# Half a first tile, the first rows on VectorE, x later, scores ahead of degrees, new rows ahead of codes in two units, and a last quarter in two parts

## The diff under test

- The first tile of `adj` comes in two halves with a semaphore for the first (`first_piece`). VectorE centres and scales the first two slots of `h` itself, with GpSimd's power alone in between; it sets the running room before instead of after. One warm-up product less of each kind.
- Of `x`, slots 2 and 3 come behind the second tile, where slots 2 to 7 came; slots 4 to 7 come one round later, and so do the rest of `x`, the biases and the cell weights.
- TensorE writes the degrees to another bank, and VectorE takes the scores' two steps ahead of the degrees' four.
- In the loop over units, `new_rows(2)` and `new_rows(3)` are called ahead of the two `code_slot` calls that they followed.
- The last quarter of the result is multiplied, added and stored in two parts, the second from bank 0.

The last edit in the diff stands alike in every engine's part. `general_layers` runs only for inputs with negative or long rows.

```diff
--- before.py
+++ after.py
...
 WIE, WHE, GAT, WHN = (n * G for n in range(4))
-WARM = 7
+WARM = 6
...
-        x_loaded = [sem(f"x_loaded{c}") for c in range(3)]
+        x_loaded = [sem(f"x_loaded{c}") for c in range(4)]
...
             return (Q, 3, 3, 1)[b]
+        PIECES = [(q, slice(0, BC)) for q in range(Q - 1)] + [(Q - 1, slice(0, 2)), (Q - 1, slice(2, BC))]
+
+        def out_bank(q, j):
+
+            return 0 if (q == Q - 1 and j >= 2) else Q + q
+
+        def quarter(t, q):
+
+            return t[:, q * (S // Q):(q + 1) * (S // Q), :].rearrange("p (h j) f -> p h j f", h=2)
+
...
             sp.dma_start(xs[:, 0:2, :], x[:, 0:2, :]).then_inc(x_loaded[0], 16)
+            sp.dma_start(tiles[:, 0:TW // 2], adj[:, 0:TW // 2]).then_inc(first_piece, 16)
             for u in range(RING):
-                sp.dma_start(tiles[:, u * TW:(u + 1) * TW], adj[:, u * TW:(u + 1) * TW]).then_inc(tile_loaded[u], 16)
+                cols = slice(u * TW if u else TW // 2, (u + 1) * TW)
+                sp.dma_start(tiles[:, cols], adj[:, cols]).then_inc(tile_loaded[u], 16)
                 if u == 1:
-                    sp.dma_start(xs[:, 2:8, :], x[:, 2:8, :]).then_inc(x_loaded[1], 16)
+                    sp.dma_start(xs[:, 2:4, :], x[:, 2:4, :]).then_inc(x_loaded[1], 16)
...
                 load_tile(1, u)
+                if u == 1:
+                    sp.dma_start(xs[:, 4:8, :], x[:, 4:8, :]).then_inc(x_loaded[3], 16)
+            for u in range(RING):
+                load_tile(2, u)
...
             for u, (rows, at, b) in enumerate(((slice(0, F), 0, bie), (slice(0, F), 3, bhe), (slice(F, P), 0, bin_), (slice(F, P), 3, bhn))):
-                load_tile(2, u)
+                load_tile(3, u)
...
             for u, (at, w) in enumerate(((WIE, wie), (WHE, whe), (WHN, whn))):
-                load_tile(3, u)
+                load_tile(4, u)
...
                     sp.dma_start(cell_w[rows, at:at + G], w).then_inc(cell_w_loaded, 16)
-            load_tile(3, 3)
+            load_tile(4, 3)
...
                 sp.dma_start(dst, src).then_inc(cell_w_loaded, 16)
-            with sp.Fori(4, S // 2) as it:
+            with sp.Fori(5, S // 2) as it:
...
                         sp.dma_start(HD[b % 2][rows, c, :], HT[c * F:(c + 1) * F, chunk(b)]).then_inc(states_loaded[b % 2], 16)
-            for q in range(Q):
-                part = slice(q * (S // Q), (q + 1) * (S // Q))
-                sp.wait_ge(final, q + 1)
-                sp.dma_start(out[:, part, :], xs[:, part, :]).then_inc(stored, 16)
+            for n, (q, js) in enumerate(PIECES):
+                sp.wait_ge(final, n + 1)
+                sp.dma_start(quarter(out, q)[:, :, js, :], quarter(xs, q)[:, :, js, :]).then_inc(stored, 16)
...
                 pool.tensor_tensor(rs, mean_var[:, 0:2, 1], c_eps, ALU.add).then_inc(rstd_step, 1)
-                pool.wait_ge(rstd_step, it * 4 + 1)
+                pool.wait_ge(rstd_step, it * 4 - 2)
                 pool.tensor_tensor(rs, rs, c_half, ALU.pow).then_inc(rstd_step, 1)
-                pool.wait_ge(rstd_step, it * 4 + 2)
+                pool.wait_ge(rstd_step, it * 4 - 1)
                 pool.tensor_tensor(nm, mean_var[:, 0:2, 0], rs, ALU.mult).then_inc(rstd_step, 1)
-                pool.wait_ge(rstd_step, it * 4 + 3)
+                pool.wait_ge(rstd_step, it * 4)
...
                     pool.tensor_tensor(low_b[:, k, :], rest[:, k, :], rest_top[:, k, :], ALU.subtract).then_inc(staged, 1)
-            factors(0)
+            pool.wait_ge(first_var, 1)
+            pool.tensor_tensor(rs_nm[:, 0, :], rs_nm[:, 0, :], c_half, ALU.pow).then_inc(rstd_step, 1)
...
             def normed_x(it):
-                act.wait_ge(rstd_step, it * 4 + 4)
+                act.wait_ge(rstd_step, it * 4 + 1)
...
                     k, half = divmod(u, 2)
+                    if it == 0 and u == 0:
+                        act.wait_ge(first_piece, 16)
...
                         normed_x(it + 1)
-            normed_x(0)
...
                     if half == own_of(slot):
-                        dve.wait_ge(tile_loaded[u], it * 16 + 16)
+                        if it == 0 and u == 0:
+                            dve.wait_ge(first_piece, 16)
+                        else:
+                            dve.wait_ge(tile_loaded[u], it * 16 + 16)
...
                             dve.wait_ge(x_loaded[1], 16)
+                        if it == 1:
+                            dve.wait_ge(x_loaded[3], 16)
...
                         dve.wait_ge(prep, it * 4 + 6)
-                        dve.wait_ge(rstd_step, it * 4 + 4)
+                        dve.wait_ge(rstd_step, it * 4 + 1)
...
                         dve.wait_ge(own_marked, 2)
+            dve.memset(room_pairs, LANE * 257).then_inc(room_clear, 1)
+            dve.memset(done_mark[:, :], 0.0)
...
             dve.wait_ge(prep, 2)
-            dve.memset(done_mark[:, :], 0.0)
             aggregate()
-            dve.memset(room_pairs, LANE * 257).then_inc(room_clear, 1)
+            dve.wait_ge(prep, 4)
+            dve.tensor_scalar(rs_nm[:, 0, :], mean_var[:, 0:2, 1], EPS, None, ALU.add).then_inc(first_var, 1)
+            for b in range(2):
+                dve.tensor_scalar(h[:, b, :], xs[:, b, :], mean_var[:, b, 0:1], 0.0, ALU.subtract, ALU.max).then_inc(first_h, 1)
+            dve.wait_ge(rstd_step, 1)
+            dve.wait_ge(first_h, 2)
+            for b in range(2):
+                dve.tensor_scalar(h[:, b, :], h[:, b, :], rs_nm[:, 0, b:b + 1], None, ALU.mult).then_inc(h_ready, 1)
...
                                   -float(UNIT * FLAG), ALU.mult, ALU.add).then_inc(weighed_v, 1)
-            dve.wait_ge(degrees, 1)
-            link(dve.tensor_copy(deg, ps[:, 3, BANK // 2:BANK // 2 + S]), flag_step)
-            link(dve.tensor_tensor(npos, deg, nz_d, ALU.add), flag_step)
-            dve.tensor_scalar(no_edge, npos, 0.5, NEG_INF, ALU.is_lt, ALU.mult).then_inc(flag_step, 1)
-            dve.tensor_scalar(n_zero, npos, -1.0, float(N), ALU.mult, ALU.add).then_inc(flag_step, 1)
...
             link(dve.scalar_tensor_tensor(out=ep, in0=mx, scalar=ALPHA, in1=mx, op0=ALU.mult, op1=ALU.max), att)
+            dve.wait_ge(degrees, 1)
+            link(dve.tensor_copy(deg, ps[:, Q + 1, 0:S]), flag_step)
+            link(dve.tensor_tensor(npos, deg, nz_d, ALU.add), flag_step)
+            dve.tensor_scalar(no_edge, npos, 0.5, NEG_INF, ALU.is_lt, ALU.mult).then_inc(flag_step, 1)
+            dve.tensor_scalar(n_zero, npos, -1.0, float(N), ALU.mult, ALU.add).then_inc(flag_step, 1)
...
                 if u + 1 < UNITS:
-                    new_rows(u + 1)
+                    if u not in (1, 2):
+                        new_rows(u + 1)
...
                     weigh(8 * u + 11)
+                if u < 2:
+                    new_rows(u + 2)
...
             dve.wait_ge(bias_added, 1)
-            for q in range(Q):
-                dve.wait_ge(projected, q + 1)
-                xq = xs[:, q * (S // Q):(q + 1) * (S // Q), :].rearrange("p (h j) f -> p h j f", h=2)
-                dve.tensor_tensor(xq, ps[:, Q + q, :].rearrange("p (j h f) -> p h j f", j=BC, h=2), xq, ALU.add)\
+            for n, (q, js) in enumerate(PIECES):
+                dve.wait_ge(projected, n + 1)
+                xq = quarter(xs, q)[:, :, js, :]
+                dve.tensor_tensor(xq, ps[:, out_bank(q, js.start), :].rearrange("p (j h f) -> p h j f", j=BC, h=2)[:, :, js, :], xq, ALU.add)\
...
                     pe.wait_ge(h_ready, slot + 1)
-                pe.wait_ge(tile_loaded[u], 16 * (n // RING) + 16)
+                if n:
+                    pe.wait_ge(tile_loaded[u], 16 * (n // RING) + 16)
+                else:
+                    pe.wait_ge(first_piece, 16)
...
                 for q in (2 * half, 2 * half + 1):
+                    if n == 0 and q == 1:
+                        pe.wait_ge(tile_loaded[0], 16)
...
             pe.wait_ge(counted, 1)
+            pe.wait_ge(moved_y, 2)
             for s in range(S):
-                last = mm(ps[:, 3, BANK // 2 + s:BANK // 2 + s + 1], counts[:, s * P:(s + 1) * P], ones[:, 0:1], True, True)
+                last = mm(ps[:, Q + 1, s:s + 1], counts[:, s * P:(s + 1) * P], ones[:, 0:1], True, True)
...
             count_behind(4)
-            pe.wait_ge(moved_y, 2)
...
                     at = q * BANK + j * P
-                    last = mm(ps[:, Q + q, j * 2 * F:(j + 1) * 2 * F], WH[:, at:at + P], w1_s[:, :], True, True)
+                    last = mm(ps[:, out_bank(q, j), j * 2 * F:(j + 1) * 2 * F], WH[:, at:at + P], w1_s[:, :], True, True)
+                    if q == Q - 1 and j == 1:
+                        last.then_inc(projected, 1)
...
-                sp.wait_ge(fast_stored, 16 * Q)
+                sp.wait_ge(fast_stored, 16 * (Q + 1))
...
```

(12 more changed lines are left out.)

## The computation

```python
# layer 0
h = maximum(layernorm(x), 0)
A = adj - diag(diag(adj))
support = concat([(A > 0) @ h, (A < 0) @ h])
edge = gru_cell(support, h, w_ih_e, w_hh_e, ...)
hw = h @ W_gat
e_plus = leaky_relu(concat([(A > 0) @ hw, (A < 0) @ hw]) @ a_gat)
att = softmax(where(A > 0, e_plus, where(A < 0, e_minus, -9e15)), axis=1)
node = gru_cell(att * A @ hw, h, w_ih_n, w_hh_n, ...)
x = x + d[:, None] * edge + d[:, None] * node      # d = diag(adj)
# layer 1
h = maximum(layernorm(x), 0)
mask = adj != 0; rank = cumsum(mask, axis=1); deg = rank[:, -1:]
k = minimum(deg, 100); pos = rank - (deg - k)
w = mask * where(pos > 0, 0.5 ** (k - pos), 0)
x = x + w @ (h @ weight) + bias
```

## Baseline

| | |
|---|---|
| time, median of 3 runs | 343.53 us (343.29 to 345.15) |
| the profiled execution | 342.75 us, its span 340.8 us |
| TensorE (PE) busy | 329.3 us, 97% of the span |
| VectorE (DVE), ScalarE (ACT), GpSimd (POOL) busy | 77%, 76%, 44% |
| 14 to 200 us: PE busy | 185.61 of 186 us, at 347 GB/s of DMA |
| 200 to 222 us: PE busy | 20.44 of 22 us, DVE 18.97 |
| 222 to 262 us: PE busy | 37.29 of 40 us, DVE 38.49, ACT 37.80 |
| 262 to 332 us: PE busy | 70.00 of 70 us, DVE 61.06 |
| first adj tile: VectorE's own block at | 6.50 us, when the tile landed |
| third adj tile: the same at | 13.37 us, when the tile landed |
| scores' products end; DVE reads degrees; then scores | 202.91; 203.74; 204.37 us |
| first product with `pp` on PE | 207.31 us, after 0.31 us idle |
| last store: from issue to landing | 2.9 us in the median of four |

### One profiled run, no edit

The page is one execution under the profiler, slowest core; times in us unless marked ns, Lnnn a source line. Parts: engine busy times, 40 slices in busy tenths (PEclk is TensorE's granted clock), DMA queues, the critical chain, the costliest instruction groups (busy, mean ns, idle before and its releaser), DMA issues.

```text
span 340.8 us, 7239 instructions
## 1 busy us (share of the span) xinstructions
PE 329.3 (97%) x2691; PEld 175.9 (52%) x2691; DVE 263.3 (77%) x620; ACT 258.2 (76%) x259; POOL 148.9 (44%) x251
## 2 busy tenths in 40 slices
PE   6999999999999999999999999999899999999995
PEld 5444554445555445555445545654455555555554
DVE  3557668877667776767777878998999999999924
ACT  4667758876776767668576689899998989989900
POOL 5231221343243234224323100138696977978870
PEclk9999999999999999999999999999999999999999
DMA  7999999999999999999999502220020000000003
GB/s 267 389 413 398 369 345 417 363 368 348 353 356 356 344 347 344 343 359 353 344 355 338 209 2 62 64 63 2 1 63 2 0 2 3 0 3 2 0 4 129
DMA packets 13975, 72.26 MB, mean 212 GB/s; under 512 B 2992, under 2 KB 4208, under 8 KB 5744
## 3 DMA queue, kind: packets, MB, share of 16 engines
q1 hardware_dynamic: 13696, 71.69, 57.4%
q10 hardware_dynamic: 240, 0.07, 0.1%
HBM read 68.60 MB, written 1.05 MB: 204 GB/s over the span
## 4 chain that ended last, share of the span: by engine, by line
PE 76%; DVE 13%; ACT 3%; DMA 3%; issue 3%; SPq 1%; POOL 0%; DVEq 0%; ACTq 0%
PE ps L917 76%; DMA tiles<-in_adj 3%; DVE signs L729 3%; DVE signs L724 2%; ACT signs L417 1%; DVE r_t L786 1%; DVE r_t L784 1%; DVE signs L739 1%; DVE nn_t L774 1%; ACT counts L438 1%; DVE tiles L768 1%; DVE nn_t L798 0%; DVE r_t L788 0%; DVE h L739 0%; DVE signs L584 0%
## 5 line engine op out<-in xcount | busy, mean ns | idle before, releaser
L417 ACT ACTIVATE signs<-tiles 128x2048 fp8e4<-128x2048 f32 x64 | 121.9, 1905 | 44.7 <-DVE tiles L670 37.9
L917 PE MATMUL ps<-tiles,h 128*64 128x512 f32 x512 | 122.3, 592 | 1.6 <-DVE tiles L670 1.6
L917 PEld LDWEIGHTS ps<-tiles,h 128*64 128x64 f32 x512 | 42.4, 137 | 43.5 <-issue 36.1
L917 PE MATMUL ps<-signs,low_b 128*64 128x512 fp8e4 (+1 forms) x364 | 60.7, 379 | 0.0
L917 PE MATMUL ps<-signs,rest_f 128*64 128x512 fp8e4 (+1 forms) x364 | 60.7, 379 | 0.0
L333 POOL TENSOR_TENSOR rest_f<-h 128x64 f32<-128x64 f32 x32 | 15.3, 477 | 99.7 <-PE ps L917 84.9
L569 DVE TENSOR_SCALAR signs<-signs 128x1024 uint16<-128x1024 uint16 x61 | 25.8, 424 | 33.8 <-PE ps L917 33.7
L584 DVE TENSOR_TENSOR signs<-room_t,signs 128x1024 uint16<-128x1024 uint16 x61 | 43.7, 717 | 0.0
L471 ACT ACTIVATE signs<-signs,flag_off 128x2048 int16<-128x2048 uint8 x20 | 39.4, 1992 | 3.9 <-PE ps L917 3.7
L917 PE MATMUL ps<-signs,h 128*64 128x512 fp8e4 x256 | 40.0, 380 | 0.4 <-ACT signs L417 0.2
L917 PEld LDWEIGHTS ps<-signs,h 128*64 128x64 bf16 x256 | 17.6, 110 | 35.2 <-issue 32.6
(11 more groups left out here) (147 smaller groups left out, 497.0 us busy)
## 6 DMA issues: line engine op xcount, KB each, us to landing
tiles<-in_adj SPq DMA_DIRECT2D x64, 1024.0 KB, 5.3
tiles<-tiles SPq DMA_DIRECT2D x16, 128.0 KB, 2.3
out<-xs SPq DMA_DIRECT2D x4, 256.0 KB, 2.9
xs<-in_x SPq DMA_DIRECT2D x5, 192.0 KB, 9.4
cell_w<-in_wie SPq DMA_DIRECT2D x2, 48.0 KB, 7.4
cell_w<-in_whe SPq DMA_DIRECT2D x2, 48.0 KB, 7.8
cell_w<-in_whn SPq DMA_DIRECT2D x2, 48.0 KB, 8.1
xs<-in_x SPq DMA_DIRECT2D x1, 64.0 KB, 2.0
```

Of the source, the lines that this page charges most:

```text
L417: act.activation(signs[:, it * (2 * N) + u * TW:it * (2 * N) + (u + 1) * TW].bitcast(FP8), tiles[:, u * TW:(u + 1) * TW], ACT.Sign, accum_ ...
L917: return pe.matmul(dst, lhsT, rhs, start=start, stop=stop, skip_group_check=True)
```

## Measured

Faster: a run takes 0.51% less time than it did.

The changed kernel takes 342.56 us (median of 20 runs, 341.21 to 343.71), the kernel before 344.36 us (median of 20 runs): the ratio is 0.9949, with a 95% interval of 0.9937 to 0.9961, so 0.5% faster, or 1.8 us. The forecast was 342.5 us.

What follows compares the result with a forecast made beforehand. TensorE was taken to bound both passes, so only its gaps could be won. Start 0.3, attention and new rows together 0.55 and tail 0.2 made 1.05 us off 343.53: 342.5 us, range 341.0 to 343.9.

Steps and rivals of the forecast that it cites:

- Start: At the first tiles: TensorE begins about 1.5 us earlier, the third tile comes about 0.3 us earlier; counted 0.3 us.
- Attention: Between scores and attention factors: taking two score steps first shortens the chain by 0.45 us, all of which stays.
- New rows: In the units: the 1.23 us gap at 244.16 closes nearly whole; of 1.9 us won, 0.55 stays, attention's gain included.
- Tail: Last addition, at 336.71, is split: VectorE finishes 0.1 us earlier, a smaller store may give as much; counted 0.2 us.
- The feared wait: Near 22 us: VectorE waits for x's slots 4 to 7, its own-block steps reach TensorE late; 344.6 us.

## Looking back

### Why the time was forecast well and the sum behind it was not

The time fell by 1.8 us where 1.05 was forecast from 343.53; the predicted 342.5 meets the measured 342.56 by luck, because the kernel before turned out slower in twenty runs (344.36) than in three. All four terms of the sum were mis-sized: the start and the new rows too small, the attention part and the tail too large.

**The main cause is that less of TensorE's time goes idle at the start and in the units, at a like clock.** Executions of both kernels fall into groups by TensorE's mean granted clock. With a mean of 0.998 or more the changed kernel averages 341.42 us (7 runs) and the kernel before 343.25 (10 runs), 1.8 us more; with 0.995 or less it is 342.84 (13 runs) against 344.46 (62 runs), 1.6 us. The traces account for that. Where the clock was kept up to there, the scores' product starts at 200.94 to 201.25 us in the four profiled kernels with the later loads and VectorE's first rows, and at 201.85 to 202.68 us in the four with the old start: the start gives 1.2 us in the mean. The units give 0.65 us, the attention part 0.1, the tail nothing. With the old start put back alone the kernel is 1.5 us slower by means (343.80 against 342.34 us; 95%: 0.8 to 2.1), with the old place of the new rows alone 0.9 us (343.24; 0.3 to 1.5); the two add up to more than the whole gain, but within these intervals.

**TensorE's clock costs both kernels about 1 us, and its share of the 1.8 us is small.** 62 of 74 runs of before and 13 of 20 of the changed kernel have a low mean clock, and it costs 1.2 us in the one (344.46 against 343.25) and 1.4 in the other (342.84 against 341.42): an estimate from these figures is 1.0 us lost on average before and 0.9 after. The prediction had no term for it, as the one execution profiled had kept its full clock (2.4 GHz). In the kernel before, TensorE ends its warm-up near 5.3 us and idles 1.6 us until the first tile's product. Three more warm-up products of each kind, and nothing else, took the kernel before from 344.47 to 342.68 us (by means 1.3 us), with 9 of 11 runs at 0.997 or more: most of its losses hang on that idle time, though no execution that lost its clock there was profiled. In the changed kernel with its first tile loaded whole, all 12 runs are at 0.994 or less and take 343.43 us; its trace shows 2.03 us of idle, then a granted clock of 0.51 from 8 to 11 us, that is mostly the lower level of 1.2 GHz. With ten warm-ups instead of six the same kernel takes 342.30. So a first tile in two halves, with an idle time of 0.69 us, keeps the clock at the start where the whole one with the same short warm-up does not. The Trainium skill, "TensorE: Matmul & The Clock Gate", section "What's actually happening", says that the array's clock follows how busy it has been of late. The traces agree with 0.51 behind 2.03 us of idle and 1.00 behind 0.37 us; but it is 1.00 also behind 1.58 us in the profiled execution of before and behind 1.77 us in that of the old start, so the idle time raises the chance of a loss and does not settle it.

**Start.** The prediction counted 0.3 us, with two reasons. That the small weights land at 8.99 us whatever the first tile does was wrong: they were used at 7.82, as they landed 5.7 us behind their issue instead of 6.9 (5.6 to 6.1 in the four traces with a half tile, 6.4 to 7.1 in the six with a whole one). That the smaller piece of `x` brings the third tile forward by about 0.3 us was right in kind and small in size: it was there 0.62 us earlier, and with the old loads put back alone it came at 13.35 us again. A further 0.28 us came from a short stall near 52 us in the profiled execution of before, which the changed kernel does not have. That makes 0.9 us between the two traces. The rest of the 1.2 us lies in the trace that the prediction read: its third tile, at 13.37 us, is the earliest of the four with the old start (13.71, 13.77 and 13.93 in the others). The term took one trace's landing times for those of all executions.

**Attention.** Predicted: 0.45 us, measured: 0.10. From the scores' product to the first product with the attention factors it takes 5.36 us in four kernels with the new order (201.71 to 207.07 in one), against 5.46 before (201.85 to 207.31). VectorE did save 0.3 us by having the scores' steps behind it when it read the degrees. But the degrees' product now waits for ScalarE's copies out of its new bank (it starts 1.07 us behind the scores' product, and 0.91 before and with this part put back), and VectorE reads the degrees 2.11 us behind the start of the scores' product instead of 1.89. The prediction had left that wait out.

**New rows.** The prediction had the move close the gap of 1.23 us, make VectorE wait 1.1 us in the next unit, and so leave 0.1 us. The mechanism was right: the gap went, VectorE then waited for TensorE's turned rows, and more than half of the win came back as a new gap two units later, 1.14 us at 272.92. The size was off: VectorE waited 0.46 us, not 1.1, so that 0.65 us stays and not 0.1. With the old place put back alone, the gaps of 1.23 and 0.34 us came back and the stretch from the attention factors to the projection took 125.53 us, as before, instead of 124.88.

**Tail.** Predicted: 0.2 us. Between the first product of the last projection and the end of the span there are 7.97 us before (332.83 to 340.8) and 8.11 after (332.49 to 340.6), so nothing was won in these traces. VectorE did end 0.24 us earlier against that product. But the first store of half a quarter took SyncE's queue 1.20 us to issue, where the four of before took 0.33 to 0.61, and the last one, for data ready at 336.82, was issued only at 337.8. No run put this part back alone.

**The feared wait.** The strongest way to a slower kernel was that VectorE waits near 22 us for the later pieces of `x` and so holds up TensorE. The wait came (VectorE idled 2.01 us for them, until 21.94 us) and cost nothing: TensorE's products ran on every 3.01 us.

**What gives time back.** Thirteen of 20 runs of the changed kernel have a low clock. The profiled one of them lost it near 203 us, where the product of the last tile takes 3.31 us instead of 1.94, and three further kernels that had kept their clock at the start lost it at the same place in their traces; where the twelve other runs lost it was not recorded. That this comes from the attention part was tried and is not so: without it, 9 of 12 runs are at 0.995 or less. Runs with the old start and ten warm-ups have a low clock less often (2 of 11, and 4 of 12 with the new attention part); why is open.

### What to carry to other kernels

Where executions differ, the trace of one is no base for a sum: look at the clocks of all runs first, and compare runs with a like clock before a gain is put down to the clock. A cheap test, some more warm-up products up to the first tile's landing, here gave 1.3 us of the mean alone, where a change of many parts gave 1.9. When a full engine's work is reordered to close a gap, follow both engines for two more units; the gap comes back smaller, not never. A transfer split at the end must be priced with the issue time of its queue.

### What the runs showed that was not expected

- 1.6 to 2.0 us of idle ahead of the first product are enough for TensorE to fall to the lower level in most runs; it then stays near 0.5 for about 3 us and that costs about 1.6 us (third tile's product 15.38 against 13.64 us, less 0.16 of landing).
- The clock is also lost near 203 us, behind short gaps only (0.36 us ahead of the scores' product, and small products of 0.94 us). Both kinds of order in the attention part show it.
- A 48 KB load on ScalarE's queue, beside 1 MB loads on SyncE's, landed 5.7 us behind its issue when the first of those was two halves, and 6.9 and 7.1 us when it was whole. That the split is the reason is argued from these traces, not shown alone.
